# Four graph layers on one core: Sine's table named by ScalarE's first instruction, relation weights scaled later, new instruction orders

## The chip, the core and the metric

The kernel runs on one core of a Trainium2 chip. The metric is the device time of one execution in microseconds (us); the times below are the median of several executions, and one more execution was profiled. The engines are TensorE (PE, its weight loads PEld), VectorE (DVE), ScalarE (ACT), GpSimd (POOL) and SyncE (SP, which issues most DMAs).

## The reference

There are 64 graphs of 128 nodes with 128 features and an integer adjacency (here 0 or 1). Four layers follow each other, each on the normalised and rectified output of the one before, each added to it:

```python
h = relu(layernorm(x)); x = x + L0(h, adj)   # attention over W, a; softmax over axis 1; elu; @ han_w + han_b
h = relu(layernorm(x)); x = x + L1(h, adj)   # relations: leaky(einsum(h, h, a_rel[r]) + t_rel[r] . cos((r+1) * time_w))
h = relu(layernorm(x)); x = x + L2(h, adj)   # attention over W, a; softmax over axis 2
h = relu(layernorm(x)); x = x + L3(h, adj)   # three steps: sum over neighbours, then a GRU cell
```

The cosine of L1 depends on the weights alone: it is computed once, near the start, as a Sine of an angle that VectorE has reduced (`encode_time`). Everything else on ScalarE is Exp, Tanh, Relu, Copy or Identity.

## The kernel before

**Tiles.** A group is four graphs side by side, 128 x 512; there are 16 groups, `g` from 0 to 15. x and adj stay in SBUF, x is updated in place after each layer and stored at the end of a group's last step.

**Stages.** Every helper is one stage of one group on one engine, and waits for semaphores of the stages that feed it. Layer 0 of a group: `norm_stats`, `centre` (DVE), `rsqrt` (POOL), `open_layer` (PE transposes), `relu_transposed` (ACT), `project` (PE), `copy_values_0` (ACT), `score_pieces_0` (POOL), `pieces_transposed` (PE), `copy_pieces` (ACT) and `spread_pieces` (DVE), `scores_0` (PE, which also needs `attention_mask`), `relu_part` (ACT), `leaky` (DVE), `exponentials` (ACT), `inverse_sum`, `scaled_values` (DVE), `mix_0` (PE), `elu_negative`, `elu_exp` (ACT), `elu_join` (DVE), `han_projection` (PE), `add_layer_0` (DVE). Layers 1 and 2 have the like; layer 3 has three GRU steps `k` = 1, 2, 3 (`neighbour_sum`, `sum_hi`, `sum_lo`, `hidden_reset`, `reset_products`, `candidate_products`, `update_products`, the gates, `gru_diff`, `update_times_diff`, `new_state`, `new_state_transposed`).

**Order.** Each engine's queue is a list of such calls, written out one by one: the order is fixed in the code, and a call that waits holds up everything behind it on its engine. Groups overlap: group g is in layer 0 while older groups are in later layers, so the queues hold a fill (the first groups), a steady stretch that repeats for each group, and a tail. `keep_clock_up(n, ...)` puts n matmuls without use into PE's queue.

**Tables of ScalarE.** The compiler puts an ACT_TABLE_LOAD before an ACTIVATE whose function is not in the table loaded last. In the kernel before there are three: at L763 (the first ACTIVATE, a Relu of one element), at L822 (Sine) and at L824 (an Exp of one element right behind it). `exponentials("L0", 0)` stands ahead of `encode_time` in ScalarE's queue, in both kernels.

**Flags.** `sum_above_one(n)` (ACT) looks whether any adj is above 1; `count_above` (PE) and `read_flag` (DVE, PE) turn that into a branch that `more_relations` and `scores_1` take. `edges_in_place(g)` (ACT) overwrites a group's adj with the edges as numbers, for `neighbour_sum`.

**Weights.** `bound_angles` (DVE) ends the angle that Sine reads, and in between scales `a_rel` (`arel_slope`, which `relation_transposed` reads); `prepare_time_terms` (DVE) takes up the result of Sine. `s_prep_dve` counts DVE's preparations; `PREP_ANGLE` is 13.

Of the kernel before, what the change touches and what calls it, by code (L numbers as in the profile page):

```python
# [33 lines left out]
ALU = mybir.AluOpType  # L34
# [5 lines left out]
SLOPE = 0.2  # L40
# [9 lines left out]
def graph_layers_kernel(nc, x, adj, l0_w, l0_a, han_w, han_b, a_rel, t_rel, time_w, l2_w, l2_a,  # L50
# [18 lines left out]
    with ctx:  # L69
# [316 lines left out]
        def _(pool):  # L386
# [117 lines left out]
            attention_mask("L0", 2)  # L504
            residual_and_bias(2)
            attention_mask("L2", 0)
            attention_mask("L1", 1)
            attention_mask("L0", 3)
            rsqrt("L1", 1)
            rsqrt("L0", 3)  # L510
            rsqrt("L2", 0)
            score_pieces_0(3)
            score_pieces_2(0)
            rsqrt("L1", 2)
            attention_mask("L2", 1)
            attention_mask("L0", 4)
            attention_mask("L1", 2)
            rsqrt("L0", 4)
            residual_and_bias(3)
            rsqrt("L3", 0)  # L520
            rsqrt("L2", 1)
            residual_and_bias(4)
            rsqrt("L1", 3)
            open_lo(0)
            score_pieces_0(4)
            score_pieces_2(1)
            attention_mask("L1", 3)
            gru_diff(1, 0)
            rsqrt("L0", 5)
            rsqrt("L2", 2)  # L530
            attention_mask("L0", 5)
            new_lo(1, 0)
            residual_and_bias(5)
# [3 lines left out]
            attention_mask("L2", 2)  # L537
            open_lo(1)
            gru_diff(2, 0)
            score_pieces_2(2)  # L540
            attention_mask("L1", 4)
            rsqrt("L0", 6)
# [3 lines left out]
            attention_mask("L0", 6)  # L546
# [4 lines left out]
            attention_mask("L1", 5)  # L551
            score_pieces_0(6)
            gru_diff(3, 0)
            open_lo(2)
            gru_diff(2, 1)
            score_pieces_2(3)
            new_lo(2, 1)
            attention_mask("L2", 3)
            rsqrt("L0", 7)
            gru_diff(1, 2)  # L560
            attention_mask("L1", 6)
            attention_mask("L0", 7)
            new_lo(1, 2)
            rsqrt("L2", 4)
# [3 lines left out]
            attention_mask("L2", 4)  # L568
# [4 lines left out]
            attention_mask("L0", 8)  # L573
            new_lo(2, 2)
            gru_diff(1, 3)
            rsqrt("L0", 8)
            residual_and_bias(7)
            attention_mask("L1", 7)
# [5 lines left out]
            attention_mask("L2", 5)  # L584
# [4 lines left out]
            attention_mask("L0", 9)  # L589
            new_lo(2, 3)  # L590
            gru_diff(1, 4)
            rsqrt("L0", 9)
            residual_and_bias(8)
            attention_mask("L1", 8)
# [5 lines left out]
            attention_mask("L2", 6)  # L600
# [4 lines left out]
            attention_mask("L0", 10)  # L605
            new_lo(2, 4)
            gru_diff(1, 5)
            rsqrt("L0", 10)
            residual_and_bias(9)
            attention_mask("L1", 9)  # L610
# [5 lines left out]
            attention_mask("L2", 7)  # L616
# [4 lines left out]
            attention_mask("L0", 11)  # L621
            new_lo(2, 5)
            gru_diff(1, 6)
            rsqrt("L0", 11)
            residual_and_bias(10)
            attention_mask("L1", 10)
# [5 lines left out]
            attention_mask("L2", 8)  # L632
# [4 lines left out]
            attention_mask("L0", 12)  # L637
            new_lo(2, 6)
            gru_diff(1, 7)
            rsqrt("L0", 12)  # L640
            residual_and_bias(11)
            attention_mask("L1", 11)
# [5 lines left out]
            attention_mask("L2", 9)  # L648
# [4 lines left out]
            attention_mask("L0", 13)  # L653
            new_lo(2, 7)
            gru_diff(1, 8)
            rsqrt("L0", 13)
            residual_and_bias(12)
            attention_mask("L1", 12)
# [5 lines left out]
            attention_mask("L2", 10)  # L664
# [4 lines left out]
            attention_mask("L0", 14)  # L669
            new_lo(2, 8)  # L670
            gru_diff(1, 9)
            rsqrt("L0", 14)
            residual_and_bias(13)
            attention_mask("L1", 13)
            new_lo(1, 9)
# [75 lines left out]
        def _(act):  # L751
# [2654 lines left out]
```

## Time and profile before

| | |
|---|---|
| median of 3 executions | 502.69 us (501.14 to 503.07) |
| profiled execution, its time | 502.23 us |
| profiled execution, its span | 499.9 us |
| PE busy | 467.8 us (94%) |
| DVE busy | 431.5 us (86%) |
| ACT busy | 429.3 us (86%) |
| POOL busy | 366.3 us (73%) |
| mean granted TensorE clock | 0.985 |

The span is what the profile covers, from the first instruction to the last; the time has 2.3 us more around it. Busy PE means a matmul was in the array by a modelled end. L followed by a number is a line of the kernel before; tiles with numbers in their names are shown without them (`prob_L` stands for `prob_L0`, `prob_L1` and `prob_L2`; tiles that end in `_S` belong to group 1 of layer 0, which borrows buffers of the GRU, so its probabilities are `hidden_n`).

### The profile page before, as it was taken

What the parts mean: (1) busy time and instruction counts of PE and PEld (TensorE: products, weight loads), DVE (VectorE), ACT (ScalarE), POOL (GpSimd) and SP (SyncE); (2) the same over time, 40 slices, a digit from 0 to 9 for tenths busy, and PEclk for the clock granted to TensorE, in tenths of its full rate; (3) what the DMA queues carried; (4) which work ended last, traced back from release to release, by engine and by line L of the source; (5) the groups of instructions that cost most, each with busy time, mean ns of one, the idle gap of its engine ahead of it and who ended that gap; (6) DMA issues with size and microseconds to landing.
All of it is one profiled execution on the core that took longest, in us unless ns stands there. A gap on an engine that the chain in (4) does not pass through costs nothing.

```text
span 499.9 us, 10094 instructions
## 1 busy us (share of the span) xinstructions
PE 467.8 (94%) x3044; PEld 402.6 (81%) x3044; DVE 431.5 (86%) x1335; ACT 429.3 (86%) x1022; POOL 366.3 (73%) x446
## 2 busy tenths in 40 slices
PE   6687778999999999999999999999999999999986
PEld 5575676878888888889898989898888888778765
DVE  7568789899899999999999999999989978887643
ACT  2848888899999999999999999999999889887652
POOL 6736575888978888889897989888884967474431
PEclk9878999999999999999999999999999999999999
DMA  7991000000000000000000000000000000000001
GB/s 185 252 291 33 2 0 2 2 2 1 0 24 2 23 2 22 1 3 22 1 23 2 22 1 24 1 23 1 22 2 24 2 22 1 24 0 22 8 14 42
DMA packets 20634, 14.35 MB, mean 29 GB/s; under 512 B 2656, under 2 KB 17760, under 8 KB 20576
## 3 DMA queue, kind: packets, MB, share of 16 engines
q1 hardware_dynamic: 19728, 13.41, 9.7%
q8 instruction: 29, 0.48, 0.4%
q10 hardware_dynamic: 848, 0.23, 0.3%
q14 instruction: 29, 0.24, 0.2%
HBM read 9.44 MB, written 4.19 MB: 27 GB/s over the span
## 4 chain that ended last, share of the span: by engine, by line
PE 66%; DVE 12%; ACT 8%; POOL 6%; issue 6%; DVEq 0%; POOLq 0%; ACTq 0%
PE ps_side L2672 6%; PE ps_row L2535 4%; PE ps_row L2561 4%; PE ps_side L2535 4%; PE ps_side L2678 3%; PE ps_z L2678 3%; PE ps_side L2680 3%; PE ps_side L2679 3%; PE ps_z L2680 3%; PE ps_z L2679 3%; PE ps_row L2647 3%; PE ps_row L2657 2%; DVE xn_L L1631 2%; PE ps_L L2640 2%; ACT prob_L L793 2%
## 5 line engine op out<-in xcount | busy, mean ns | idle before, releaser
L427 POOL TENSOR_TENSOR diff<-hTf,gate_r 128x512 f32<-128x512 f32 x48 | 62.7, 1315 | 27.4 <-ACT gate_r L894 27.3
L793 ACT ACTIVATE prob_L<-prob_L,negm_L 128x128 f32<-128x128 f32 x188 | 73.1, 401 | 2.0 <-DVE negm_L L1676 2.0
L411 POOL TENSOR_TENSOR rstd_L<-veps_L,minus_half 128x4 f32<-128x4 f32 x63 | 69.3, 1100 | 5.3
L432 POOL TENSOR_TENSOR hT_lo<-hTf,hT_hi 128x512 fp32r<-128x512 f32 x32 | 41.9, 1308 | 36.0 <-ACT hT_hi L900 35.9
L1631 DVE SCALAR_TENSOR_TENSOR xn_L<-x_sb,stats_L,rstd_L 128x128 f32<-128x128 f32 x192 | 59.4, 374 | 5.9 <-POOL rstd_L L411 3.3
L2672 PEld LDWEIGHTS ps_side<-adj_sb,hN 128*128 128x128 f32 x384 | 48.7, 192 | 4.9 <-ACT hN L906 2.0
L456 POOL TENSOR_SCALAR mask_L<-adj_sb 128x512 bf16<-128x512 int32 x31 | 51.7, 1668 | 0.8 <-issue 0.8
L2672 PE MATMUL ps_side<-adj_sb,hN 128*128 128x128 f32 x384 | 51.0, 276 | 0.8 <-ACT hN L906 0.8
L1619 DVE BATCH_NORM_STATS2 stats_L<-x_sb 128x6 f32<-128x256 f32 x126 | 47.1, 423 | 1.6 <-DVE many L1897 0.8
L1726 DVE TENSOR_TENSOR ag_lo<-ps_side,ag_hi 128x512 fp32r<-128x512 f32 x48 | 32.8, 684 | 9.3 <-ACT ag_hi L867 8.3
L1733 DVE SCALAR_TENSOR_TENSOR gate_r<-gate_r,hidden_n 128x512 f32<-128x512 f32 x48 | 32.8, 682 | 9.4 <-ACT gate_r L883 6.4
L1747 DVE SCALAR_TENSOR_TENSOR gate_z<-gate_z,diff 128x512 f32<-128x512 f32 x48 | 34.7, 726 | 6.0 <-POOL diff L427 6.0
L883 ACT ACTIVATE gate_r<-ps_side,bias_r 128x512 f32<-128x512 f32 x48 | 32.8, 684 | 7.9 <-PE ps_side L2680 7.5
L894 ACT ACTIVATE gate_r<-gate_r,b_ih_cols 128x512 f32<-128x512 f32 x48 | 35.1, 731 | 5.1 <-DVE gate_r L1740 4.6
L793 ACT ACTIVATION_READ_ACCUMULATOR prob_L<-prob_L,negm_L 128x1 f32 x188 | 37.5, 199 | 0.0
L453 POOL TENSOR_SCALAR mask_L<-adj_sb 128x512 bf16<-128x512 int32 x16 | 35.4, 2210 | 1.1
L1758 DVE SCALAR_TENSOR_TENSOR hTf<-gate_z,gate_r 128x512 f32<-128x512 f32 x48 | 34.5, 718 | 1.1
L875 ACT ACTIVATE hidden_n<-ps_hn,bias_n 128x512 f32<-128x512 f32 x48 | 32.8, 684 | 2.8 <-PE ps_hn L2680 2.6
L1676 DVE CUSTOM_DVE_ANT_0 prob_L<-ps_row,prob_L 128x128 f32<-128x128 f32 x124 | 28.5, 285 | 6.9 <-ACT prob_L L784 4.9
L867 ACT ACTIVATE ag_hi<-ps_side 128x512 fp32r<-128x512 f32 x48 | 28.8, 600 | 6.6 <-PE ps_side L2672 6.5
L1740 DVE TENSOR_TENSOR gate_r<-gate_r,ps_row 128x512 f32<-128x512 f32 x48 | 32.7, 681 | 1.5 <-PE ps_row L2680 0.6
L2561 PE MATMUL ps_row<-w_aug_L,hT_L 128*128 128x130 f32 x248 | 33.1, 277 | 0.7 <-ACT hT_L L768 0.7
(241 smaller groups left out, 1541.8 us busy)
## 6 DMA issues: line engine op xcount, KB each, us to landing
out_dram<-x_sb SPq DMA_DIRECT2D x16, 256.0 KB, 2.3
x_sb<-in_x_dram SPq DMA_DIRECT2D x1, 768.0 KB, 7.0
adj_sb<-in_adj_dram SPq DMA_DIRECT2D x1, 768.0 KB, 7.0
x_sb<-in_x_dram SPq DMA_DIRECT2D x2, 256.0 KB, 3.8
adj_sb<-in_adj_dram SPq DMA_DIRECT2D x2, 256.0 KB, 4.2
w_ih_sb<-in_L_gnn_w_ih_dram SPq DMA_DIRECT2D x1, 192.0 KB, 4.6
w_hh_sb<-in_L_gnn_w_hh_dram SPq DMA_DIRECT2D x1, 192.0 KB, 4.8
w_l_sb<-in_L_gnn_weight_dram SPq DMA_DIRECT2D x1, 192.0 KB, 3.0
```

What stands on the lines that cost most here:

```text
L411: nc.gpsimd.tensor_tensor(rstd[u][:, :], veps[u][:, :], minus_half[:, :], ALU.pow).then_inc(rstd_done[s], 1)
L427: nc.gpsimd.tensor_tensor(diff[k][:, :], hTf[k][:, :], gate_r[k][:, :], ALU.subtract).then_inc(diff_done[k], 1)
L432: nc.gpsimd.tensor_tensor(hT_lo[k + 1][:, :], hTf[k + 1][:, :], hT_hi[k + 1][:, :].bitcast(F32), ALU.subtract).then_inc(new_hT_lo[k], 1)
L453: nc.gpsimd.tensor_scalar(mask[u][:, :], adj_g, 1, 0.0, ALU.is_equal, ALU.is_equal).then_inc(mask_done[s], 1)
L456: nc.gpsimd.tensor_scalar(mask[u][:, :], adj_g, 0, None, ALU.is_le if s == "L0" else ALU.is_equal)\
L793: last = nc.scalar.activation(part(prob[u], b), part(prob[u], b), ACT.Exp, bias=negm[u][:, b:b + 1], scale=-1.0, accum_out=psum_row[u][:, ...
L894: nc.scalar.activation(gate_r[k][:, :], gate_r[k][:, :], ACT.Tanh, bias=b_ih_cols[:, 2:3]).then_inc(n_done[k], 1)
L1619: last = nc.vector.bn_stats(stats[u][:, b:b + 2, :].rearrange("p b c -> p (b c)"), pair.rearrange("p (b d) -> p d b", b=2))
L1631: last = nc.vector.scalar_tensor_tensor(part(xn[s], b), graph(x_sb, g, b), stats[s][:, b, 1:2], rstd[s][:, b:b + 1].to_broadcast([P, D]), ...
L2535: last = nc.tensor.transpose(part(dst, b), part(src, b), ident[:, :])
L2561: last = nc.tensor.matmul(projected_half(u)[:, b // 2, (b % 2) * DA:(b % 2 + 1) * DA], part(hT[u], b), w_aug[s][:, :], start=True, stop=True)
L2672: last = nc.tensor.matmul(part(ps_mix, b), part(hN[k], b), graph(adj_sb, g, b).bitcast(F32), start=True, stop=True)
```

## The change

The first ACTIVATE is a Sine of one element instead of a Relu. The scaling of `a_rel` moves from `bound_angles` to `prepare_time_terms`. The four queues get new orders with the same calls; PE's unused matmuls change in number and place. Cut to what the text speaks of:

```diff
@@ gpsimd
             rsqrt("L0", 0)
             attention_mask("L0", 0)
             score_pieces_0(0)
+            rsqrt("L0", 1)
+            residual_and_bias(0)
+            residual_and_bias(1)
             attention_mask("L0", 1)
-            residual_and_bias(0)
-            rsqrt("L0", 1)
             score_pieces_0(1)
+            attention_mask("L2", 0)
+            attention_mask("L1", 0)
             rsqrt("L0", 2)
-            attention_mask("L1", 0)
-            residual_and_bias(1)
             rsqrt("L1", 0)
...
@@ scalar
-            nc.scalar.activation(wait_rider[:, 1:2], minus_one[0:1, :], ACT.Relu)
+            nc.scalar.activation(wait_rider[:, 1:2], minus_one[0:1, :], ACT.Sin)
...
-                    act.wait_ge(s_prep_dve, PREP_ANGLE)
+                    act.wait_ge(s_prep_dve, PREP_ANGLE + 1)
...
             exponentials("L0", 0)
             copy_values_0(1)
             encode_time()
-            sum_above_one(0)
             elu_negative(0)
             copy_pieces("L0", 1)
             elu_exp(0)
             relu_part("L0", 1)
+            sum_above_one(0)
+            relu_transposed("L0", 2)
             exponentials("L0", 1)
-            relu_transposed("L0", 2)
             copy_values_0(2)
             layer_1_input(0)
...
             relu_part("L0", 2)
+            edges_in_place(0)
             exponentials("L1", 0)
...
-            edges_in_place(0)
             relu_transposed("L0", 3)
...
+            candidate(3, 2)
             new_nodes(1, 3)
-            candidate(3, 2)
...
-            edges_in_place(4)
             open_nodes(4)
             add_hidden_bias(2, 3)
+            edges_in_place(4)
             reset_gate(2, 3)
-            copy_pieces("L0", 8)
             open_state(4)
             open_state_hi(4)
+            copy_pieces("L0", 8)
@@ vector
             def bound_angles():
                 after_prep(nc.vector.tensor_scalar(angle[:, :], angle[:, :], math.pi / 2,
                                                    PI_BELOW, ALU.add, ALU.min))
+                after_prep(nc.vector.tensor_scalar_max(angle[:, :], angle[:, :], -PI_BELOW))
+                assert dve_steps[0] == PREP_ANGLE
+
+            def prepare_time_terms():
                 dve.wait_ge(s_w_l1, 16 * N_L1)
                 nc.vector.tensor_scalar(arel_slope[:, :], arel_cols[:, :], SLOPE, None, ALU.mult)
-                after_prep(nc.vector.tensor_scalar_max(angle[:, :], angle[:, :], -PI_BELOW))
-                assert dve_steps[0] == PREP_ANGLE
-
-            def prepare_time_terms():
                 dve.wait_ge(s_prep_act, 1)
...
             prepare_time_terms()
+            spread_pieces("L0", 1)
+            elu_join(0)
             centre(2)
-            elu_join(0)
-            spread_pieces("L0", 1)
-            leaky("L0", 1)
             add_layer_0(0)
             norm_stats("L1", 0)
+            leaky("L0", 1)
             read_flag(0)
+            normalise("L1", 0)
             inverse_sum("L0", 1)
-            normalise("L1", 0)
             norm_stats("L0", 3)
...
+            add_layer_0(1)
             prepare_hidden()
-            add_layer_0(1)
...
             update_times_diff(3, 14)
+            sum_lo(3, 15)
             new_state(3, 14)
-            sum_lo(3, 15)
             reset_times_hidden(3, 15)
@@ tensor
             mix_0(0)
             pieces_transposed("L0", 1)
-            keep_clock_up(7, ps["L1"])
+            keep_clock_up(4, ps["L1"])
             scores_0(1)
             han_projection(0)
             transpose_weights()
             open_layer("L0", 2)
             count_above(*FLAG_SUMS[0])
-            keep_clock_up(2, ps["L1"])
             project("L0", 2, (values_copied["L0"], 0))
...
             prob_transposed("L1", 0)
+            keep_clock_up(3, ps_mix, (layer_done["L0"], 1))
             mix("L1", 0, xn["L1"])
             mix_0(2)
             weight_products()
             han_projection(2)
-            keep_clock_up(2, ps_mix, (layer_done["L0"], 1))
+            keep_clock_up(2, ps_mix)
...
             new_state_transposed(3, 2, (ag_lo_done[3], 3))
+            reset_products(3, 3)
             prob_transposed("L2", 5)
-            reset_products(3, 3)
...
-            keep_clock_up(11, ps["L0"], (layer_done["L0"], 15))
+            keep_clock_up(9, ps["L0"], (layer_done["L0"], 15))
```

What is left out exchanges neighbours in the queues in the same way, group by group.

## Rows read from the trace of the kernel before

**Rows 1.** Engines by stage: length, busy time (instructions) each, PE clock, DMA share, GB/s.

```profile
0.00:56.00 56.00, 39.96 (x249) 35.24 (x250) 38.02 (x139) 34.02 (x74) 32.40 (x57) 0.88 0.64 170
56.00:112.00 56.00, 48.61 (x343) 40.41 (x343) 50.77 (x190) 50.10 (x137) 43.07 (x60) 1.00 0.01 2
...
165.00:390.00 225.00, 225.00 (x1518) 198.23 (x1518) 214.72 (x674) 215.54 (x536) 189.48 (x221) 1.00 0.04 12
390.00:480.00 90.00, 88.56 (x510) 72.48 (x509) 70.08 (x173) 73.18 (x149) 52.95 (x55) 1.00 0.05 13
480.00:500.00 20.00, 13.10 (x85) 11.00 (x83) 8.57 (x13) 6.15 (x10) 5.54 (x4) 0.96 0.09 26
```

**Rows 2.** Chain that ended last, in the steady stretch: start, us, work.

```profile
191.66 0.89 PE ps_side L2672 x8
...
218.47 0.89 PE ps_side L2672 x8
```

**Rows 3.** Timeline of ScalarE, first 27 us: start, us, work [idle before <-releaser].

```profile
14.78 0.40 ACT L793 ACTIVATE prob_L<-prob_L,negm_L 128x128 f32<-128x128 f32 x1 [0.39 <-DVE negm_L L1676]
...
17.20 1.28 ACT L822 ACT_TABLE_LOAD   x1
18.50 0.47 ACT L822 ACTIVATE angle<-angle 128x320 f32<-128x320 f32 x1
18.98 1.28 ACT L824 ACT_TABLE_LOAD   x1
...
20.39 2.41 ACT L924 ACTIVATE looked_through<-adj_sb,minus_one 128x2560 bf16<-128x2560 int32 x1
...
23.39 0.27 ACT L816 ACTIVATE piecesT_S<-ps_side 32x128 bf16<-32x128 f32 x1
23.68 0.63 ACT L841 ACTIVATE elu<-elu 128x512 f32<-128x512 f32 x1
26.77 0.60 ACT L784 ACTIVATE hidden_n<-ps_side 128x512 f32<-128x512 f32 x1 [2.46 <-PE ps_side L2589]
```

**Rows 4.** Timeline of VectorE, 15 to 34 us.

```profile
15.02 0.17 DVE L1832 TENSOR_SCALAR arel_slope<-arel_cols 128x5 f32<-128x5 f32 x1
...
19.00 0.49 DVE L1838 TENSOR_TENSOR angle<-angle,trel_rows 128x320 f32<-128x320 f32 x1 [1.36 <-ACT angle L822]
...
24.35 0.69 DVE L1705 SCALAR_TENSOR_TENSOR elu<-elu,ps_row 128x512 f32<-128x512 f32 x1 [3.28 <-ACT elu L841]
24.95 0.67 DVE L1777 TENSOR_TENSOR spread_S<-ps_side,chosen 32x512 bf16<-32x512 f32 x1
...
33.07 1.13 DVE L1631 SCALAR_TENSOR_TENSOR xn_L<-x_sb,stats_L,rstd_L 128x128 f32<-128x128 f32 x4
```

**Rows 5.** Timeline of TensorE, 19 to 32 us.

```profile
19.08 1.78 PE L2542 MATMUL ps_L<-ident 128*128 128x128 f32 x14
25.72 0.59 PE L2575 MATMUL ps_side<-spread_S,piecesT_S 128*128 128x512 bf16 x1 [4.86 <-issue]
...
26.53 2.02 PE L2657 MATMUL ps_row<-hanw,elu 128*128 128x128 f32 x8
...
31.40 0.19 PE L2733 MATMUL ps_z<-ones,above 128*1 128x1 f32 x2
```

**Rows 6.** TensorE by stretch: length, busy time (instructions), clock, DMA share, GB/s.

```profile
20.80:25.70 4.90, 0.06 (x1) 0.84 1.04 293
25.70:31.00 5.30, 5.28 (x27) 0.51 1.06 294
...
38.00:44.00 6.00, 2.56 (x20) 1.00 0.14 40
```

**Rows 7.** Timeline of ScalarE, 40 to 51 us.

```profile
40.20 0.40 ACT L793 ACTIVATE prob_L<-prob_L,negm_L 128x128 f32<-128x128 f32 x1 [0.51 <-DVE negm_L L1676]
...
50.82 0.71 ACT L915 ACTIVATE adj_sb<-mask_L,ones 128x512 f32<-128x512 bf16 x1
```

**Rows 8.** Timeline of VectorE, near the end.

```profile
490.64 0.69 DVE L1733 SCALAR_TENSOR_TENSOR gate_r<-gate_r,hidden_n 128x512 f32<-128x512 f32 x1 [1.78 <-ACT gate_r L883]
```

More of the change, by code:

```diff
@@ L980, in _ @@
             sum_above_one(3)
-            edges_in_place(1)
             open_nodes(0)
@@ L1075, in _ @@
             relation_transposed(5)
+            candidate(1, 2)
+            sum_hi(3, 1)
+            relu_part("L2", 3)
             update_gate(1, 2)
-            relu_part("L2", 3)
-            sum_hi(3, 1)
-            candidate(1, 2)
-            exponentials("L2", 3)
             elu_negative(6)
             elu_exp(6)
+            exponentials("L2", 3)
             add_hidden_bias(3, 1)
@@ L2012, in _ @@
             update_times_diff(2, 0)
-            norm_stats("L0", 6)
-            new_state(2, 0)
-            spread_pieces("L2", 2)
-            inverse_sum("L0", 5)
-            reset_times_hidden(1, 1)
-            scaled_values(5)
+            new_state(2, 0)
+            inverse_sum("L0", 5)
+            scaled_values(5)
+            reset_times_hidden(1, 1)
+            spread_pieces("L2", 2)
+            add_input_part(1, 1)
+            norm_stats("L0", 6)
+            norm_stats("L2", 3)
             leaky("L2", 2)
-            norm_stats("L2", 3)
-            add_input_part(1, 1)
+            elu_join(5)
+            more_relations(4)
+            sum_lo(3, 0)
             centre(6)
-            more_relations(4)
+            update_times_diff(1, 1)
             inverse_sum("L2", 2)
-            norm_stats("L0", 7)
-            elu_join(5)
-            update_times_diff(1, 1)
-            sum_lo(3, 0)
             new_state(1, 1)
+            leaky("L1", 4)
             add_layer_0(5)
-            leaky("L1", 4)
             add_attention("L2", 2)
+            norm_stats("L3", 2)
             norm_stats("L1", 5)
-            norm_stats("L3", 2)
             reset_times_hidden(3, 0)
-            sum_lo(2, 1)
             add_input_part(3, 0)
             normalise("L3", 2)
-            centre(7)
+            sum_lo(2, 1)
+            norm_stats("L0", 7)
             normalise("L2", 3)
+            normalise("L1", 5)
             reset_times_hidden(2, 1)
-            normalise("L1", 5)
             add_input_part(2, 1)
+            spread_pieces("L0", 6)
+            sum_lo(1, 2)
             inverse_sum("L1", 4)
-            spread_pieces("L0", 6)
             add_attention("L1", 4)
-            sum_lo(1, 2)
             update_times_diff(2, 1)
@@ L2398, in _ @@
             leaky("L2", 12)
+            norm_stats("L2", 13)
+            sum_lo(3, 10)
             more_relations(14)
-            sum_lo(3, 10)
-            norm_stats("L2", 13)
             update_times_diff(1, 11)
+            new_state(1, 11)
             add_gru(9)
-            new_state(1, 11)
             inverse_sum("L2", 12)
```

535 lines of the change are left out of this document (268 added, 267 removed).

## Prediction

> **What bounds the kernel now.** I read three views, in this order. The table of engines by stage says where time can be won at all [rows 1]: from 165 to 390 us TensorE is busy for 225.00 of 225.00 us at full clock, so there no order of the queues can win anything. In the first 112 us TensorE is idle for 16.0 + 7.4 = 23.4 us, and in the last 20 for 6.9 us. The chain of waits gives the period of the steady stretch: the same neighbour sum comes again after 218.47 - 191.66 = 26.8 us [rows 2], so 225 us are 8.4 periods. Last, the timelines of the first 34 us, engine by engine, for the places that the diff touches. There the largest single idle time of TensorE is 4.86 us, before `scores_0(1)` at 25.72 [rows 5]. Its row names no releaser; the two inputs that came last are `copy_pieces("L0", 1)` on ScalarE, done at 23.66, and `spread_pieces("L0", 1)` on VectorE, done at 25.62 [rows 3, 4]. Both stood behind other work: the first behind `sum_above_one(0)` (2.41 us), the second behind `elu_join(0)`, which waited for `elu_exp(0)`, behind the same 2.41 us. What a group gains here reaches the end if nothing later makes up for it, since the loads from DRAM are nearly done by 38 to 44 us (share 0.14) [rows 6] and TensorE is the bound afterwards.
>
> **Sine's table.** The trace shows that neither table serves both functions: a load of 1.28 us stands before Sine, and another one before the Exp behind it [rows 3]. `exponentials("L0", 0)` stays ahead of `encode_time`. So a table of Sine that is loaded first is thrown out at 14.78 us by Exp, and the loads at L822 and L824 stay: four loads instead of three, and the new one on the chain, between `leaky("L0", 0)` and the first Exp. ScalarE waits 0.39 us there; if the load runs in that wait it costs 0.89, otherwise 1.28. If Sine's table didn't hold Relu either, a load would fall earlier as well, for which no row gives more than another 1.28. I take 1.28, the whole of a measured load; the ends are 0 (no load, below) and 2.56. All of ScalarE up to the end of the Exp at L824 comes 1.28 later.
>
> The Trainium skill ("ScalarE: Activation LUTs", "What ACT_TABLE_LOAD costs") adds a drain of about 1380 ns to the 1283 ns of each load. The rows differ: Sine starts 0.02 us after its load ends (18.50 against 17.20 + 1.28) [rows 3]. By the page my sum would be 1.4 us worse, 500.9 us; it is the rival of the drain below.
>
> **`sum_above_one(0)` behind `relu_part("L0", 1)`.** This takes 2.41 us out of the way of three stages: the shift there is +1.28 - 2.41 = -1.13. `copy_pieces("L0", 1)` runs from 22.26 to 22.53, `elu_exp(0)` ends at 24.31 - 1.13 = 23.18 [rows 3]. The sum itself goes where ScalarE waited 2.46 us for TensorE (before 26.77); without that cover it would cost its 2.41 again.
>
> **`spread_pieces("L0", 1)` ahead of `elu_join(0)`.** VectorE was free from 24.35 - 3.28 = 21.07 on, with `centre(2)` in it, an operation of the size of the 0.69 that follow [rows 4]. With `centre(2)` behind, it is free at 20.4 + 1.28 = 21.7, and the spread ends at 22.35. So ScalarE's copy is last, and `scores_0(1)` starts at about 22.6 (the old one came 0.10 after its last input): 3.1 us earlier. `han_projection(0)` waits for `elu_join(0)`: 23.18 + 0.03 + 0.69 = 23.9, start 23.95 instead of 26.53, which is **-2.6 us**. From there to `normalise("L1", 0)` at 33.07 the chain is the old one (projection, weight transposes, count, flag) [rows 4, 5], and -2.6 is carried on. The count also needs `sum_above_one(0)`, which ends at about 23.65 + 0.60 + 2.5 = 26.75; the count comes at 31.40 - 2.6 = 28.8, so this is covered by 2 us.
>
> **TensorE's clock there.** It was granted 0.51 from 25.7 to 31.0, the lower of its two levels (1.2 GHz), after 4.84 idle us of 4.90, and came back after that stretch of work without a gap [rows 6]. In the change the four unused matmuls end at about 20.3 + 1.0 = 21.3 (seven took 1.78) [rows 5], so the idle time is 1.3 us instead of 4.9, and the work without a gap begins at 23.95. At full clock the 4.87 us from 26.53 to 31.40 would be 2.4, but the flag could only come 2.0 earlier, because of the 26.75 above. I have the ends 0 and -2.0 and take **-0.6**: nearer to the slow end, since TensorE is still mostly idle ahead of `scores_0(1)`, and the work afterwards begins 1.8 us sooner and so may win back its clock sooner.
>
> **What I cost at nothing.** `arel_slope` (0.17 us) moves into VectorE's wait of 1.36 us for Sine [rows 4]; the weights for it were there at 15.02 without a wait; without cover it is 0.1. `PREP_ANGLE + 1` is reached by about 21 us, and its waiter `relation_transposed(0)` comes behind `normalise("L1", 0)`. `edges_in_place(0)` (0.71) goes before `exponentials("L1", 0)`, where ScalarE waited 0.51, and leaves its old place [rows 7]: 0.2 at most. The three unused matmuls before `mix("L1", 0)` fall in a stretch where TensorE is busy for 2.56 of 6.00 us [rows 6]. The other exchanges of the fill are neighbours of 0.2 to 1.3 us on VectorE and ScalarE, which have some 5 to 6 us free between 56 and 112 [rows 1]; their sum I take as 0, with ends of 1.5 us to either side. The steady orders can win nothing. In the tail, `new_state(3, 14)` goes behind `sum_lo(3, 15)` into a wait of 1.78 us [rows 8], and the two unused matmuls fewer end no chain.
>
> **Sum.** -2.6 - 0.6 = -3.2 us. The profiled execution's 502.23 gives 499.0; it lies 0.46 below the median of the runs shown, 502.69, so against the median I predict **499.5 us**.
>
> **Rivals.**
> *The gain is lost before the steady stretch* (no change). VectorE and ScalarE are busy for 50.8 and 50.1 of the 56 us after 56 [rows 1]. If it is they that set the start of the saturated stretch, and the new orders of groups 4 to 6 keep them waiting for 1.5 to 3 us, what remains is -0.2 to -1.7: 501.0 to 502.5. For it speaks that they are close to full; against it, that their own work starts earlier, too, into VectorE's 18 idle us of the first 56.
> *A stall in each steady period* (slower). VectorE has 4.6% and ScalarE 4.2% free there [rows 1], 1.1 us in a period, and moving `edges_in_place` (0.71) [rows 7] behind `add_hidden_bias`, or another late stage, can make TensorE wait once in every group. At 0.4 us for 8.4 periods the gain is gone; from 0.7 us on the kernel is over 0.5% slower; at the whole 0.71 it is 6.0 - 3.2 = +2.8, 505.5. Against it: TensorE's queue, which has no idle time there, lets the others run ahead.
> *The clock stays up* (faster still): -2.6 - 2.0 = -4.6, 498.1; with the load in the wait, 497.7. For it speaks the short idle time, against it that little was done in it.
> *The change does what it names*: Sine's table is loaded once, and serves Exp as well, so two loads go. Then -3.2 - 1.28 - 2.56 gives 495.6. Against it stand the two loads in the rows.
>
> *A load holds ScalarE for longer than its row.* Were the new load followed by as much idle time again, 1.28, the sum would be -3.2 + 1.28 = -1.9, 500.8 us, no change. Against it stands the Sine that starts 0.02 after its load [rows 3]. (This is the drain of the page named above.)
>
> **How the numbers follow.** My forecast, -2.2 to -4, has 0.42; the clock that stays up 0.17; the gain lost 0.27; the stall in each period 0.11; one table 0.02; the drain 0.01. I say once that 0.5% is 2.5 us, about what a measurement of this kernel can tell from no change; it puts the border at 500.2. The forecast is so near to it that I give 0.05 of its chance to no change: faster 0.42 - 0.05 + 0.17 + 0.02 = 0.56, 0.27 + 0.05 + 0.01 = 0.33 for no change, and 0.11 slower. The range reaches from the case of the clock, less 1.5 us of the other exchanges (496.5), to a stall of half the size above (503.5); the likeliest case's own range is 498.0 to 500.5.
>
> **What the profile would show.** Right: four table loads, the second between 14.4 and 16.1 us; `scores_0(1)` at about 22.6; `han_projection(0)` at about 24; `normalise("L1", 0)` near 30; TensorE without idle time from some 3 us earlier on, the same 26.8 us a period, and the same tail. Wrong: a TensorE that waits in every period; a shift of 3 us at 40 that is gone at 112; or a `scores_0(1)` that still starts after 25, because mask or flag or a DMA is later than I think.

## The result, and the profile after

The changed kernel takes 498.46 us (median; 497.44 to 499.17) beside 502.65 for the kernel before in the same comparison: a ratio of 0.992 (95% interval 0.9894 to 0.9947), faster by 0.8%. Its profiled execution took 498.53 us, with a span of 496.5. The prediction was 499.5.

The engines by stage, in the columns of [rows 1]:

```profile
0.00:56.00 56.00, 40.99 (x265) 34.41 (x265) 42.57 (x158) 39.59 (x90) 37.05 (x65) 0.94 0.63 170
56.00:112.00 56.00, 50.62 (x356) 43.20 (x357) 51.46 (x182) 50.38 (x134) 43.84 (x56) 1.00 0.01 1
...
165.00:390.00 225.00, 225.00 (x1498) 195.31 (x1498) 213.47 (x668) 215.15 (x526) 184.67 (x223) 1.00 0.04 12
390.00:480.00 90.00, 87.51 (x510) 71.84 (x509) 67.41 (x164) 71.11 (x144) 51.92 (x52) 1.00 0.05 13
```

The fill is fuller, and its clock 0.94 instead of 0.88. From 165 to 390 us TensorE is busy for 225.00 of 225.00 us as before, but with 1498 matmuls in place of 1518: a busy share of 100% hides that the same time holds less work. The chain of waits says how much less, in the rows that answer to [rows 2]:

```profile
185.95 0.89 PE ps_side L2672 x8
...
213.02 0.89 PE ps_side L2672 x8
```

The period is 27.07 us, no longer 26.8. So two effects of opposite sign are at work, and the lead over the kernel before has to be followed through the run. I take it from the start of one and the same neighbour sum in the timelines of TensorE:

| where in the changed kernel | before | after | lead |
|---|---|---|---|
| `normalise("L1", 0)` | 33.07 | 28.12 | 4.95 us |
| neighbour sum, start of the steady stretch | 175.32 | 169.33 | 5.99 us |
| the same sum, seven groups on | 362.94 | 358.91 | 4.03 us |
| last neighbour sum | 486.37 | 481.64 | 4.73 us |
| end of the span | 499.9 | 496.5 | 3.4 us |

A lead of 6 us is won in the fill. Two of them are lost again in the steady stretch, 0.28 in each period; 0.7 come back behind it; and 1.3 go in the last 15 us.

**The start, engine by engine.** ScalarE, in answer to [rows 3]:

```profile
14.05 0.60 ACT L768 ACTIVATE gate_z<-ps_side 128x512 f32<-128x512 f32 x1
14.66 1.28 ACT L793 ACT_TABLE_LOAD   x1
15.96 0.40 ACT L793 ACTIVATE prob_L<-prob_L,negm_L 128x128 f32<-128x128 f32 x1
...
21.89 0.27 ACT L816 ACTIVATE piecesT_S<-ps_side 32x128 bf16<-32x128 f32 x1
22.19 0.63 ACT L841 ACTIVATE elu<-elu 128x512 f32<-128x512 f32 x1
22.87 0.60 ACT L784 ACTIVATE hidden_n<-ps_side 128x512 f32<-128x512 f32 x1
23.36 2.42 ACT L924 ACTIVATE looked_through<-adj_sb,minus_one 128x2560 bf16<-128x2560 int32 x1
```

The fourth load is there. It starts with the end of the ACTIVATE ahead of it (14.65), that is, within the old wait of 0.39 us, and the Exp follows 0.02 us behind it. The Exp starts 1.18 us later than before; 0.23 of them this execution had already at ScalarE's first `relu_transposed` (7.68 against 7.45), so 0.95 are left for the load. The long look at the adjacency, 2.42 us, now stands behind all three stages that it used to hold up, and ScalarE's 2.46 us of waiting [rows 3] are gone. VectorE and TensorE, in answer to [rows 4, 5]:

```profile
21.29 0.68 DVE L1777 TENSOR_TENSOR spread_S<-ps_side,chosen 32x512 bf16<-32x512 f32 x1
22.85 0.69 DVE L1705 SCALAR_TENSOR_TENSOR elu<-elu,ps_row 128x512 f32<-128x512 f32 x1 [0.88 <-ACT elu L841]
...
28.12 1.14 DVE L1631 SCALAR_TENSOR_TENSOR xn_L<-x_sb,stats_L,rstd_L 128x128 f32<-128x128 f32 x4 [0.96 <-POOL rstd_L L411]
```

```profile
20.60 1.11 PE L2542 MATMUL ps_L<-ident 128*128 128x128 f32 x8
22.22 0.39 PE L2575 MATMUL ps_side<-spread_S,piecesT_S 128*128 128x512 bf16 x1 [0.51 <-ACT piecesT_S L816]
...
23.59 1.16 PE L2657 MATMUL ps_row<-hanw,elu 128*128 128x128 f32 x8 [0.76 <-DVE elu L1705]
...
26.39 0.19 PE L2733 MATMUL ps_z<-ones,above 128*1 128x1 f32 x2
```

`scores_0(1)` starts at 22.22 instead of 25.72 and now has a releaser, the copy on ScalarE. `han_projection(0)` takes 1.16 us where it took 2.02: it runs at the upper of TensorE's two levels. The same two stretches as in [rows 6], and the one behind them:

```profile
20.80:25.70 4.90, 3.63 (x32) 3.15 (x32) 3.26 (x8) 4.79 (x8) 4.35 (x4) 1.00 1.05 306
25.70:31.00 5.30, 2.80 (x23) 2.10 (x22) 4.31 (x21) 3.86 (x14) 2.54 (x6) 1.00 1.05 293
31.00:36.00 5.00, 4.79 (x28) 4.07 (x29) 3.66 (x16) 3.65 (x8) 2.85 (x3) 0.66 1.06 291
```

The granted clock is 1.00 where it was 0.51. A stretch at a lower clock (0.66) follows at 31 to 36, and there the lead is about 1 us smaller for some time: `elu_join` of group 1 starts at 34.62 instead of 38.44, 3.8 us ahead.

### The profile page after: what moved, and what is told of

Read it like the earlier page. It is cut to its first block, busy times and chain, and to the rows that moved or that the text cites. A ratio compares the mean times of both kernels' runs of the same rounds, so it can differ in the third digit from the quotient of the medians.

```text
span 496.5 us, 10078 instructions
## 1 busy us (share of the span) xinstructions
PE 467.9 (94%) x3036; PEld 399.9 (81%) x3036; DVE 431.4 (87%) x1335; ACT 432.3 (87%) x1023; POOL 362.8 (73%) x446
## 3 DMA queue, kind: packets, MB, share of 16 engines
HBM read 9.44 MB, written 4.19 MB: 27 GB/s over the span
## 4 chain that ended last, share of the span: by engine, by line
PE 77%; DVE 10%; ACT 6%; issue 4%; POOL 2%; DVEq 0%; POOLq 0%
PE ps_side L2672 8%; PE ps_row L2535 5%; PE ps_row L2561 5%; PE ps_side L2678 4%; PE ps_side L2679 4%; PE ps_side L2680 4%; PE ps_z L2678 4%; PE ps_side L2535 4%; PE ps_z L2680 4%; PE ps_z L2679 4%; PE ps_row L2647 3%; PE ps_L L2640 3%; PE ps_row L2657 2%; PE ps_hn L2678 2%; PE ps_L L2535 2%
## 5 line engine op out<-in xcount | busy, mean ns | idle before, releaser
L427 POOL TENSOR_TENSOR diff<-hTf,gate_r 128x512 f32<-128x512 f32 x48 | 64.1, 1345 | 28.0 <-ACT gate_r L894 28.0
L411 POOL TENSOR_TENSOR rstd_L<-veps_L,minus_half 128x4 f32<-128x4 f32 x63 | 68.3, 1084 | 5.2
L432 POOL TENSOR_TENSOR hT_lo<-hTf,hT_hi 128x512 fp32r<-128x512 f32 x32 | 42.3, 1322 | 36.0 <-ACT hT_hi L900 35.9
L1631 DVE SCALAR_TENSOR_TENSOR xn_L<-x_sb,stats_L,rstd_L 128x128 f32<-128x128 f32 x192 | 58.4, 368 | 8.8 <-ACT hN L852 3.8
L456 POOL TENSOR_SCALAR mask_L<-adj_sb 128x512 bf16<-128x512 int32 x31 | 47.7, 1539 | 1.6 <-ACT adj_sb L915 1.6
L1747 DVE SCALAR_TENSOR_TENSOR gate_z<-gate_z,diff 128x512 f32<-128x512 f32 x48 | 33.9, 706 | 8.5 <-POOL diff L427 8.2
L438 POOL TENSOR_TENSOR hT_lo<-hTf,hT_hi 128x512 fp32r<-128x512 f32 x16 | 23.2, 1452 | 16.2 <-ACT hT_hi L861 16.2
L889 ACT ACTIVATE gate_z<-ps_z,bias_z 128x512 f32<-128x512 f32 x48 | 33.0, 687 | 2.1 <-PE ps_z L2680 1.8
L2561 PEld LDWEIGHTS ps_row<-w_aug_L,hT_L 128*128 128x128 f32 x248 | 30.5, 190 | 4.7 <-ACT hT_L L768 4.0
```

Of the source, the lines that this page charges most:

```text
L411: nc.gpsimd.tensor_tensor(rstd[u][:, :], veps[u][:, :], minus_half[:, :], ALU.pow).then_inc(rstd_done[s], 1)
L427: nc.gpsimd.tensor_tensor(diff[k][:, :], hTf[k][:, :], gate_r[k][:, :], ALU.subtract).then_inc(diff_done[k], 1)
L432: nc.gpsimd.tensor_tensor(hT_lo[k + 1][:, :], hTf[k + 1][:, :], hT_hi[k + 1][:, :].bitcast(F32), ALU.subtract).then_inc(new_hT_lo[k], 1)
L456: nc.gpsimd.tensor_scalar(mask[u][:, :], adj_g, 0, None, ALU.is_le if s == "L0" else ALU.is_equal)\
L1631: last = nc.vector.scalar_tensor_tensor(part(xn[s], b), graph(x_sb, g, b), stats[s][:, b, 1:2], rstd[s][:, b:b + 1].to_broadcast([P, D]), ...
L2561: last = nc.tensor.matmul(projected_half(u)[:, b // 2, (b % 2) * DA:(b % 2 + 1) * DA], part(hT[u], b), w_aug[s][:, :], start=True, stop=True)
```

## The experiments

Twelve kernels were run. Each row is one kernel: the median, the ratio to the kernel before with its 95% interval, and from its profiled execution the period (seven periods of the steady stretch, divided by seven), the lead over the kernel before at the sums of 175.32, 362.94 and 486.37 us there, and the time from the last neighbour sum to the end.

| kernel | us | ratio | period | leads | last part |
|---|---|---|---|---|---|
| before | 502.65 | | 26.80 | | 13.5 |
| after | 498.46 | 0.992 (0.9894 to 0.9947) | 27.08 | 5.99, 4.03, 4.73 | 14.9 |
| old_orders_from_7 | 497.90 | 0.9907 (0.9885 to 0.993) | 26.81 | 5.76, 5.69, 5.35 | 14.9 |
| new_orders_from_7 | 504.41 | 1.004 (1.0023 to 1.0057) | 27.07 | 0.65, -1.24, -0.52 | 13.5 |
| tail_11 | 498.00 | 0.9912 (0.9891 to 0.9934) | 27.08 | 5.43, 3.50, 4.19 | 13.5 |
| relu_first | 497.88 | 0.9908 (0.9882 to 0.9933) | 27.07 | 6.47, 4.59, 5.26 | 13.6 |
| edges_back | 499.17 | 0.9912 (0.988 to 0.9945) | 27.06 | 4.57, 2.77, 3.26 | 14.8 |
| scalar_old_from_7 | 501.77 | 0.9994 (0.9973 to 1.0015) | 26.92 | 4.93, 4.14, 0.48 | 13.5 |
| two_moves | 498.33 | 0.9899 (0.9861 to 0.9938) | 26.81 | 3.80, 3.78, 3.80 | 14.0 |
| sine_first | 503.75 | 1.0028 (1.0008 to 1.0047) | 26.81 | -0.91, -0.99, -1.06 | 14.1 |
| times_diff_back | 500.07 | 0.9958 (0.9941 to 0.9975) | 27.31 | 5.06, 1.52, 2.21 | 13.5 |
| diff_and_pieces_back | 498.89 | 0.9944 (0.9919 to 0.997) | 27.18 | 5.91, 3.29, 3.97 | 13.5 |
| old_from_7_relu_first | 497.03 | 0.9895 (0.9874 to 0.9917) | 26.81 | 6.28, 6.21, 5.89 | 13.5 |
| no_unused_4 | 500.39 | 0.9958 (0.9939 to 0.9977) | 27.07 | 2.85, 0.99, 1.64 | 14.9 |

The ratios are to the kernel before on the same chip (they are not the quotient of the two medians), whose median was 502.96 for the four kernels sent first (old_orders_from_7 to relu_first), 502.31 for the next four, 502.26 for the last. How far the other columns can be trusted is in the table itself. Seven kernels have the fill of the changed kernel with four loads and four unused matmuls (after, old_orders_from_7, tail_11, edges_back, scalar_old_from_7, times_diff_back, diff_and_pieces_back): their lead at 175 us is 4.57 to 5.99, 5.38 in the mean, so a single execution can lie 0.8 us from that mean. Part of this comes ahead of everything that the change moves: ScalarE's first `relu_transposed` starts between 6.67 and 7.68 us in the profiled executions, at 7.45 in that of the kernel before. And some profiled executions are not typical of their kernel: new_orders_from_7's (502.63) and old_from_7_relu_first's (495.94) are the fastest of theirs, no_unused_4's (501.54) and edges_back's (500.05) the slowest. The period of the five with the changed steady orders (after, new_orders_from_7, tail_11, relu_first, no_unused_4) is 27.07 to 27.08.

**Old or new orders behind group 7.** All four queues are exchanged at a place where both orders have done the same calls (some 140 us). In old_orders_from_7 the lists of the kernel before follow there, in new_orders_from_7 it is the reverse. GpSimd's first lines of the former, against the changed kernel:

```diff
             score_pieces_0(7)
+            attention_mask("L2", 4)
             open_lo(3)
             gru_diff(2, 2)
             gru_diff(3, 1)
             score_pieces_2(4)
-            attention_mask("L2", 4)
+            attention_mask("L0", 8)
...
```

> The fill of the changed kernel up to group 7 of layer 0 (some 140 us), with the orders of the kernel before on all four engines from there to the end, the 11 unused matmuls of the tail among them; Sine's table and the weights stay as changed. Theory: the fill has won 6.0 us by 165 us and the new steady orders lose 0.27 us in each period. Then the period is 26.8 us again, the neighbour sums at 200 to 380 us stay 5.5 to 6.5 us ahead of the kernel before, and the time is 498.5 - 2.1 (no loss in the steady stretch) - 1.3 (TensorE's clock in the tail stays up) + 0.9 (what the new orders win when the steady stretch ends) = 496.0. Rival: the period of 27.07 is a price of the fill itself (groups that follow each other at another distance), and comes back whatever the orders are: 497.2 to 498.5, with a period of 27.0 to 27.1.

> The reverse: the kernel before up to group 7 of layer 0, the changed orders from there on (with 9 unused matmuls in the tail). Theory: nothing of the fill's gain, and the losses of the steady orders and of the tail's clock: 502.65 + 2.1 + 1.3 - 0.9 = 505.1, period 27.07. Rival (the period hangs on the fill): period 26.8, 502.65 + 1.3 - 0.9 = 503.0.

The chain of old_orders_from_7, over one period:

```profile
185.93 0.89 PE ps_side L2672 x8
...
212.76 0.89 PE ps_side L2672 x8
```

The period is 26.8 again and the lead stays (5.76, 5.69); in the reverse kernel the period is 27.07 and the kernel before is made 1.9 us slower over the same seven groups (0.65 to -1.24). So the loss belongs to the new steady orders, not to the fill. The time of 496.0 that I expected did not come (497.90): the lead at the last sum is 0.6 us larger than after's, where I had reckoned 1.2, and the last part took 14.9 again, although the 11 old unused matmuls were in it.

**Eleven unused matmuls in the tail, and one Relu.** The first line is tail_11, the second relu_first; old_from_7_relu_first, further down, is the second with the old orders from group 7 on.

```diff
-            keep_clock_up(9, ps["L0"], (layer_done["L0"], 15))
+            keep_clock_up(11, ps["L0"], (layer_done["L0"], 15))
...
-            nc.scalar.activation(wait_rider[:, 1:2], minus_one[0:1, :], ACT.Sin)
+            nc.scalar.activation(wait_rider[:, 1:2], minus_one[0:1, :], ACT.Relu)
```

> The changed kernel with 11 in place of 9 in the last call of unused matmuls on ps of L0. Theory: the granted clock fell behind the shorter row of unused matmuls and cost the last 15 us 1.3 us; with 11 the clock in the last 20 us is 0.95 or more again and the time 497.2. Rival: the clock falls for another reason (what went before it), and nothing changes: 498.5; or the two more delay the next transposes, 498.7.

> The changed kernel with Relu in the first instruction instead of Sine: the load at 14.66 goes, three loads remain. Theory: the load cost what the first Exp was later against the wait, 0.95 us, and the chain to the first rows of layer 1 carries it: scores_0(1) at 21.3, normalise of layer 1, group 0, near 27.2, time 497.5. Rival 1: the flag and the stages behind it take it up (498.5, no change at 112 us). Rival 2: TensorE's clock shifts with it, by up to 1 us to either side: 496.5 or 499.5.

My theory on the tail falls. These are the 5 us behind the last neighbour sum, in the columns of [rows 1]; first of the changed kernel (9):

```profile
481.64:486.64 5.00, 5.00 (x19) 4.19 (x20) 1.29 (x2) 1.46 (x3) 0.46 (x1) 0.66 0.00 0
```

of relu_first (9):

```profile
481.11:486.11 5.00, 4.98 (x27) 3.96 (x28) 1.99 (x4) 1.98 (x3) 0.45 (x1) 1.00 0.00 0
```

of old_orders_from_7 (11):

```profile
481.02:486.02 5.00, 5.00 (x21) 4.35 (x22) 0.69 (x1) 1.44 (x3) 0.90 (x1) 0.66 0.00 0
```

In all fourteen kernels the last part takes 14.8 to 14.9 us where the clock is 0.66 there, and 13.5 to 14.1 where it is 1.00; tail_11 has 13.5, at 1.00. So both occur with 9 (0.66 in three profiled executions of eight) and with 11 (in one of six). Two kernels whose last sum lies 0.1 us apart (481.11 and 481.02) differ in it. So the 1.3 us that the profiled execution of the changed kernel lost at the end are not tied to the two matmuls, though fourteen executions are too few to say that the two make it no more frequent; what decides from one execution to the next was not found.

For the load, relu_first alone says little: 497.88 beside 498.46, within the uncertainty. With old_from_7_relu_first there are two executions of this fill with three loads, 6.47 and 6.28 ahead at 175, against 5.38 in the mean of seven with four. That would put the load's price near 1.0, but both executions were 0.9 to 1.1 us faster than the median of their kernel, and 0.69 of relu_first's lead is there at the first `relu_transposed` (6.76). Counted from each execution's own first `relu_transposed`, the lead at `normalise("L1", 0)` is 5.18 to 5.21 us in six of the seven (4.86 in edges_back) and 5.38 and 5.85 in the two: there the load's price is 0.2 to 0.7. In this fill it is not known more closely.

**Sine first, and nothing else.** The same line, changed in the kernel before.

> The kernel before with Sine in place of Relu in the first instruction, and nothing else. Theory: one load more, 1.28 us less the 0.39 of the wait in which it can run: the first Exp 0.9 later, all of the fill and the end 0.9 later, 503.6. Rival 1: the load costs nothing at the end because a later wait (the flag, the adjacency's DMA) takes it up: 502.7. Rival 2: it moves the stretch of TensorE's low clock and costs 2 us or more.

```profile
14.56 1.28 ACT L793 ACT_TABLE_LOAD   x1
15.86 0.40 ACT L793 ACTIVATE prob_L<-prob_L,negm_L 128x128 f32<-128x128 f32 x1
```

The first Exp comes at 15.86, where it was 14.78 [rows 3]; 0.14 of these 1.08 us the execution had already at its first `relu_transposed` (7.59). The kernel is 0.57 behind at `normalise("L1", 0)`, 0.91 at 175 us and 1.06 at the last sum; the median is 1.4 us slower, with an interval that lies above 1 (1.0008 to 1.0047). At the Exp the load costs its 1.28 less the wait in which it can run, and about as much is found at the end. The Trainium skill ("ScalarE: Activation LUTs", "What ACT_TABLE_LOAD costs") counts about 1380 ns of drain besides. No row here shows it: the Exp starts 0.02 us after its load. By an estimate with the page's figure the kernel would be some 2.3 us behind.

**Two exchanges alone.** ScalarE's and VectorE's lists, against the kernel before:

```diff
-            sum_above_one(0)
             elu_negative(0)
             copy_pieces("L0", 1)
             elu_exp(0)
             relu_part("L0", 1)
+            sum_above_one(0)
...
-            centre(2)
-            elu_join(0)
             spread_pieces("L0", 1)
+            elu_join(0)
+            centre(2)
```

> The kernel before with two exchanges alone: sum_above_one(0) behind relu_part of layer 0, group 1, and on VectorE spread_pieces of group 1, elu_join(0), centre(2) in this order. Theory: these two carry the fill's gain. With no new load the copy of the pieces ends at 21.3, elu_exp at 21.9, han_projection(0) starts near 22.8 instead of 26.5, and the neighbour sums from 165 us on are 3.5 to 6 us ahead, with a period of 26.8: 497.5 to 499. Rival: the start is won and then lost, since VectorE's and ScalarE's queues of groups 1 to 6 were made for the late start: less than 1.5 us ahead at 165 us, 501.2 or more.

498.33 us: as fast as the whole change within the uncertainty, from two of its exchanges. The stretches of [rows 6] in this kernel, then the first rows of layer 1:

```profile
20.80:25.70 4.90, 4.12 (x37) 3.73 (x36) 4.12 (x12) 4.28 (x7) 2.90 (x2) 1.00 1.05 304
25.70:31.00 5.30, 3.51 (x24) 2.90 (x25) 4.11 (x14) 3.17 (x12) 2.43 (x6) 0.95 1.04 294
```

```profile
28.06 1.13 DVE L1631 SCALAR_TENSOR_TENSOR xn_L<-x_sb,stats_L,rstd_L 128x128 f32<-128x128 f32 x4
```

So the higher clock (1.00 and 0.95) comes with these two exchanges, with the seven unused matmuls of the kernel before, and the first rows of layer 1 are as early as in the changed kernel (28.12). The lead is 5.01 there, 3.80 at 175, 3.78 at 363 and 3.80 at the last sum: 1.2 us are lost between 28 and 175 us, but nothing in the steady stretch, since its orders are the old ones.

What the rest of the change is worth in the fill is not settled. By the leads at 175 us it is 6.4 (two executions with three loads) - 3.8 = 2.6 us, before the price of the load. The times don't confirm that: old_from_7_relu_first differs from two_moves in the rest of the fill alone, and their ratios are 0.9895 and 0.9899, with wide intervals. The profiled execution of the former is the fastest of its four, that of the latter the slowest.

**Where the steady 0.27 comes from.** The weight loads of TensorE show its waits even where the matmuls look gapless. Waits of the weight loads, 161.6 to 386.6 us, of the kernel before:

```profile
PEld ps_row L2620 <- issue: 1.9, 7, 0.3
PEld ps_row L2561 <- ACT hT_L L768: 1.4, 8, 0.2
```

and of the changed kernel (total, times, longest):

```profile
PEld ps_row L2561 <- ACT hT_L L768: 2.3, 8, 0.3
PEld ps_row L2620 <- issue: 1.9, 7, 0.3
PEld ps_row L2570 <- POOL pieces_L L473: 1.5, 7, 0.2
```

Two of the changed kernel's waits are new or longer, once a period: `project("L2")` waits for ScalarE's `relu_transposed`, and `pieces_transposed("L2")` for GpSimd's pieces. The prediction's rival had named `edges_in_place`; so it went first (edges_back, groups 4 to 11, against the changed kernel), then all of ScalarE's queue.

```diff
             copy_values_0(8)
+            edges_in_place(4)
             open_nodes(4)
             add_hidden_bias(2, 3)
-            edges_in_place(4)
```

> The changed kernel with edges_in_place(4) to (11) alone put back ahead of open_nodes in ScalarE's queue. Theory: in the changed order ScalarE waits 0.24 us for open_nodes' input, does the 0.71 us of the edges behind it and so comes late to reset_gate(2), copy_pieces and relu_transposed of layer 2, for which TensorE's weight load waits; the period goes from 27.07 back to 26.8 to 26.9, and the distance to the kernel before stays at 5.5 to 6.5 us up to 380 us: 2 us less than the changed kernel at that point. Rival: another exchange of the steady orders makes the stall (the masks on GpSimd ahead of score_pieces_2, or neighbour_sum(1) ahead of candidate_products(2) on TensorE); then the period stays at 27.0 to 27.1.

> The changed kernel with the whole of ScalarE's queue from group 7 on in the order before (edges, copy_pieces and candidate(3) there), the other three engines as changed. Theory: as the run with the edges alone, 26.8 to 26.9 a period. If the edges alone don't do it and this does, it is copy_pieces or candidate(3); if neither does, it is not ScalarE (period 27.0 to 27.1).

The edges alone change nothing (27.06): the theory falls, and with it the place that I had named in the rival. All of ScalarE's old queue takes 0.16 off (26.92), and the longer wait for `hT_L` shrinks to 0.3 us in all; the wait for the pieces stays (1.3). Its time, 501.77, is no price of that: it loses 3.2 us between 395 and 440 us, where the steady stretch ends, presumably because ScalarE's old queue does not fit the other three there.

The pieces are four small operations of GpSimd in a row. The timeline of all engines around the last of them in one period of the changed kernel (TensorE's matmuls left out):

```profile
236.76 0.56 POOL L470 TENSOR_SCALAR pieces_L<-parts_left_L 128x8 bf16<-128x8 f32 x1
237.14 0.68 DVE L1641 TENSOR_TENSOR xn_L<-x_sb,stats_L 128x512 f32<-128x512 f32 x1
237.40 0.48 POOL L473 TENSOR_TENSOR pieces_L<-parts_left_L,pieces_L 128x8 bf16<-128x8 f32 x1
...
237.85 1.50 POOL L456 TENSOR_SCALAR mask_L<-adj_sb 128x512 bf16<-128x512 int32 x1
...
237.94 0.10 PEld L2570 LDWEIGHTS ps_row<-unit_b,pieces_L 128*128 128x128 bf16 x1 [0.22 <-POOL pieces_L L473]
```

and of the kernel before:

```profile
242.56 0.18 DVE L1686 RECIPROCAL inverse_L<-rowsum_L 128x4 f32<-128x4 f32 x1
242.75 0.21 POOL L473 TENSOR_TENSOR pieces_L<-parts_left_L,pieces_L 128x8 bf16<-128x8 f32 x1
...
242.90 0.68 DVE L1747 SCALAR_TENSOR_TENSOR gate_z<-gate_z,diff 128x512 f32<-128x512 f32 x1
242.92 2.00 POOL L456 TENSOR_SCALAR mask_L<-adj_sb 128x512 bf16<-128x512 int32 x1
```

The same 128x8 operation takes 0.48 us beside `centre` (L1641) and ends 0.06 behind it, and a weight load of TensorE waits 0.22 for it; behind a reciprocal of 128x4 it takes 0.21. VectorE's new order has `update_times_diff(3)` ahead of `centre`, which brings `centre` beside it. The Trainium skill ("SBUF — State Buffer", "SBUF: two separate sides") has a rule that fits: VectorE with two inputs in SBUF and GpSimd hold one pair of ports by turns, a whole instruction long. The small operation that ends 0.06 us behind `centre` agrees with it. So this exchange was undone (times_diff_back, groups 1 to 8 of layer 3: the first part), and then `copy_pieces` on ScalarE too (diff_and_pieces_back: both parts).

```diff
-            update_times_diff(3, 3)
             centre(10)
             inverse_sum("L0", 9)
+            update_times_diff(3, 3)
...
             reset_gate(2, 3)
+            copy_pieces("L0", 8)
             open_state(4)
             open_state_hi(4)
-            copy_pieces("L0", 8)
```

> The changed kernel with update_times_diff(3, 1) to (3, 8) alone put back on VectorE, from ahead of centre to behind inverse_sum of layer 0. Theory: in the changed order the last of GpSimd's small operations for score_pieces_2 (L473, 128x8) runs beside centre's 128x512 operation on VectorE and takes 0.48 instead of 0.21 us, TensorE's weight load for pieces_transposed of layer 2 waits for it (1.5 us in 7 periods), and that is half of the 0.27. Then L473's mean over both layers is 0.26 to 0.29 us again, the wait is gone, and the period is 26.9 to 26.95; 1.2 us less is lost up to 380 us than in the changed kernel. Rival: the order of the masks on GpSimd or the neighbour sum on TensorE makes the wait: period 27.07, L473 at 0.38.

> The same, and copy_pieces of layer 0, groups 7 to 15, put back ahead of open_state in ScalarE's queue. Theory: the other half is ScalarE's relu_transposed of layer 2 (the weight load of project waits 2.2 us for it in 8 periods), late because open_state and open_state_hi now run ahead of copy_pieces; with both back the period is 26.8 and nothing of the gain is lost between 165 and 370 us. Rival: the exchange of candidate(3) and new_nodes(1) makes that half: 26.9 to 26.95 as in the run with the times_diff alone.

In times_diff_back the small operation is fast again, and the period is longer, 27.31. The same place in its timeline:

```profile
238.81 0.21 POOL L473 TENSOR_TENSOR pieces_L<-parts_left_L,pieces_L 128x8 bf16<-128x8 f32 x1
...
238.95 0.68 DVE L1747 SCALAR_TENSOR_TENSOR gate_z<-gate_z,diff 128x512 f32<-128x512 f32 x1
238.98 2.01 POOL L456 TENSOR_SCALAR mask_L<-adj_sb 128x512 bf16<-128x512 int32 x1
...
241.11 0.10 PEld L2620 LDWEIGHTS ps_row<-mask_L,ident_b 128*128 128x128 bf16 x1 [0.66 <-issue]
241.14 0.38 PE L2620 MATMUL ps_row<-mask_L,ident_b 128*128 128x512 bf16 x1 [0.26 <-POOL mask_L L456]
```

Behind the pieces stands, in GpSimd's new order, the mask of layer 2, for which `scores_2` (L2620) waits a moment later. With `update_times_diff` (L1747) put back, it is the mask that starts beside it, takes 2.01 us instead of 1.50, and holds up TensorE: L2620's weight loads wait 4.6 us in 7 periods, where it was 1.9. In the kernel before the mask at this place is as slow (2.00), but it is that of layer 0, for which nobody waited yet. So the theory was half right: the small operation is slowed as I said, but the exchanges of VectorE and GpSimd hang together, and neither is undone alone. The step for ScalarE held: with `copy_pieces` back as well the period falls by 0.13 (27.31 to 27.18), and the wait for `hT_L` from 2.2 to 0.3 us. (The totals of the waits are no prices: 1.9 us less of this wait made seven periods 0.9 us shorter.) That leaves some 0.15 of the 0.27, by difference, for the other queues. The exchanges of VectorE and GpSimd shown here are the likely cause, but the two were not undone as a pair, and TensorE's own new order (`neighbour_sum(1)` ahead of `candidate_products(2)`, for one) was not undone at all.

**Without the four unused matmuls.**

```diff
             pieces_transposed("L0", 1)
-            keep_clock_up(4, ps["L1"])
             scores_0(1)
```

> The changed kernel without the four unused matmuls ahead of scores_0(1). Theory: they bridge the time in which TensorE has nothing to do; without them it is idle for 2 us or more ahead of scores_0(1), and the granted clock of 24 to 28 us falls from 1.00 to 0.5 or 0.6: han_projection(0) takes 2.0 instead of 1.16, and the first rows of layer 1 come 1.5 to 2.5 us later; by the end 1 to 2.5 us, 499.5 to 501. Rival: the short idle time alone keeps the clock; nothing changes, 498.5.

The stretches of [rows 6] in this kernel, then its flag and the operation behind it:

```profile
20.80:25.70 4.90, 2.51 (x18) 2.44 (x20) 3.26 (x8) 4.79 (x8) 4.34 (x4) 0.89 1.06 300
25.70:31.00 5.30, 3.63 (x22) 3.00 (x20) 3.20 (x18) 3.07 (x13) 1.41 (x3) 0.78 1.05 292
```

```profile
28.21 0.15 DVE L1897 TENSOR_SCALAR many<-ps_z 1x1 int32<-1x1 f32 x1 [1.11 <-PE ps_z L2733]
29.31 1.14 DVE L1631 SCALAR_TENSOR_TENSOR xn_L<-x_sb,stats_L,rstd_L 128x128 f32<-128x128 f32 x4 [0.95 <-DVE many L1897]
```

The projection still has the upper clock (1.17 us at 23.58), but the weight transposes behind it do not (0.65 and 0.50 in the two stretches of 2 us from 24 us on). The count comes at 27.98 instead of 26.39 and the first rows of layer 1 1.2 us later; at 175 us the lead is 2.85, 1.7 below the smallest of the seven. The mean granted clock is 0.979 to 0.982 in all six executions, 0.989 in all four of the changed kernel. The ratio is 0.0038 above after's, 1.9 us, though the two intervals overlap a little (from 0.9939 to 0.9947). Four matmuls without use, 1.11 us of TensorE's idle time, are worth 1.2 us at the first rows of layer 1 and about 2 at the end.

**Both better parts together.**

> The changed fill up to group 7, the old orders behind it, and Relu in the first instruction: three loads. Theory: 5.3 us ahead at the last neighbour sum as measured with four loads, and the load's price of 0.5 to 0.9 besides: 5.8 to 6.3 us ahead, 496.5; faster than both kernels. Rival: without the load the low-clock stretch falls elsewhere in the fill, and it stays at 5.3: 497.5.

497.03 us, the lowest median of all, 0.9895 (0.9874 to 0.9917): 6.28 ahead at 175, 5.89 at the last sum. Against the changed kernel's own 0.992 the intervals overlap, so this much is shown: it is faster than the kernel before; that it beats the changed one rests on the leads, of an execution that was the fastest of four, and not on the medians.

## Why the prediction was right

The time is 1.0 us below the forecast and inside the range. But several steps were off, and they offset each other, so that the sum comes this near is partly luck. What was right is the mechanism of the gain: the two moves, and their way to the end.

- **Sine's table.** Four loads, as forecast, the second at 14.66. At the first Exp the price was near the lower value that I gave, 0.89 with the load in the wait: 0.95 in the changed kernel and 0.94 in sine_first, counted from their first `relu_transposed`; I had taken 1.28.
- **The two moves.** Right, and nearly to the size: `scores_0(1)` at 22.22 (about 22.6 forecast), `han_projection(0)` at 23.59 (23.95), -2.94 for -2.6; the smaller price of the load makes the difference. two_moves shows that they carry a gain to the end, 3.8 us without the load; the higher clock is in it.
- **The clock.** I had the ends 0 and -2.0 and took -0.6, nearer to the wrong one. From `han_projection(0)` to `normalise("L1", 0)` it is 4.53 us where it was 6.54: the full -2.0. That rival, the clock that stays up, came true at this place. The argument against it, that TensorE is still mostly idle ahead of `scores_0(1)`, was wrong: from 20.60 to 22.22 the unused matmuls alone fill 1.11 of 1.62 us, and no_unused_4 shows that the higher clock behind hangs on them.
- **The exchanges taken as 0, with ends of 1.5.** In the fill they won 2.6 us over the two moves by the leads of three executions, beyond that end, and 0.2 by the ratios; how much it is, and which of them did it, stays open. The rival of a gain lost before the steady stretch is out: the lead is 4.95 us at 28 and 5.99 at 169.
- **"The steady orders can win nothing."** They won nothing and lost 0.27 us in each period, 2.0 in seven. This is the step that failed, and the forecast of the same 26.8 us with it: I asked what the steady orders could win and put what they could cost at nothing in the sum. The rival of a stall in each period had the mechanism but not its place: not the edges, but `copy_pieces` on ScalarE (0.13), and for the rest probably `update_times_diff` on VectorE with the masks on GpSimd. I argued with TensorE's busy 225.00 us, which are the same in both kernels.
- **The tail, 0.** Nothing shows it wrong: the 1.3 us of the profiled execution go with a lower clock that comes with 9 and with 11 unused matmuls.

From the rows, -4.73 at the last sum and +1.3 in the tail make the span's -3.4; forecast were -3.2 all from the first 31 us.

## What to carry to other kernels

A stage that is busy for 100% of its time can still get slower: compare the period between two like events, and the waits of the weight loads, not the busy share. Where an order is changed in many places at once, try the few exchanges that the profile names by themselves: two of them gave here, in time, all that the whole gave. And before a lead of one profiled execution is called a gain, see where among its kernel's times that execution lies, and whether the lead was there ahead of the first changed call. An exchange that puts an operation of VectorE beside another one of GpSimd has to be judged together with what follows on GpSimd, since the slowed operation may be the next one that TensorE waits for.

## What the runs showed of the hardware

- A table load starts as soon as the ACTIVATE ahead of it has ended, in a wait for the data of the next one, and so costs its 1.28 us less that wait (0.95 and 0.94 at the first Exp here).
- A GpSimd operation of 128x8 took 0.21 us, or 0.48 beside a 128x512 operation of VectorE, and a mask of 128x512 took 1.50 or, beside one, 2.01.
- Four unused matmuls in an idle time of TensorE decided over the granted clock from 24 to 28 us, 2 us behind them (1.00 with them, 0.65 and 0.50 without).
- In the tail the granted clock behind the last neighbour sum was 1.00 or 0.66 with the same queues around it, worth 1.3 us; what chooses was not found.
